# Reordered preparation, small fills masked on TensorE, bias products in row pairs, and weighting inside attention's last pass

## The diff under test

- Preparation: `tab_v` is made by one VectorE operation in place of 16 ScalarE activations; the last chunk's angles, the norm of batch 0, the moves and the transforms get another order; eight of the ten transforms and the fold of the second pair of layers go into the slot of batch 0; the cleared `v_aug` is two tensors; TensorE waits for `k_taken` at the first fills only.
- Fills of both pairs of heads: TensorE adds the mask to the diagonal blocks (identity times mask, bf16), and VectorE takes one plain maximum over all four blocks in place of four masked reductions.
- `kf` is weighted inside attention's last slot, one layer per group of heads.
- Second part: the order of the loads; the bias rows stand at partitions 0 to 2 and again at 32 to 34, so that the products of three rows come in pairs, ahead of the fp32 products; the bias product of the layers is 512 columns wide in place of 256; the loop over layers 1 to 3 is written out.

```diff
         N_CH = len(chunks)
         BANKS = (1, 3, 0, 2, 4)
-        LATE = [("transform", p) for p in range(len(BANKS))] + [("bias", lay) for lay in range(NL)]
+        LATE = ([("fold", 1)], [("transform", 2)], [("transform", 3)], [("transform", 4)], [("transform", 5)],
+                [("transform", 6)], [("transform", 7), ("transform", 8)], [("transform", 9), ("bias", 0)],
+                [("bias", 1), ("bias", 2)], [("bias", 3)])
...
@@ -541,9 +558,6 @@
                     nc.scalar.activation(tmp[:, 5], tmp[:, 4], ACT.Sin).then_inc(act_small, 1)
                     nc.scalar.activation(tmp[:, 6], tmp[:, 4], ACT.Sin, scale=0.5).then_inc(act_small, 1)
                     act.wait_ge(turn_ready, 1)
-                    for b in range(NB_):
-                        last = nc.scalar.activation(tab_v[:, :, :, b], Y, ACT.Copy, scale=float(NA * b))
-                    last.then_inc(turns, 1)
                     for a in range(NA):
...
@@ -617,30 +631,27 @@
                     self.first_tables()
                     for ci in range(4):
                         self.sines(ci)
+                    self.gamma_sums()
                     for ci in range(4, N_CH - 1):
                         self.sines(ci)
                         self.take_k(ci - 4)
                     self.take_k(3)
+                    self.take_xT(0, 0)
                     self.keep_k(0, 0, QN)
-                    self.take_xT(0, 0)
                     self.sines(N_CH - 1)
+                    self.high(0, 0)
+                    self.take_k(4)
+                    self.mid(0, 0)
+                    self.take_k(5)
+                    self.high(0, 1)
                     act.wait_ge(t_loaded, 16 * 6)
-                    self.take_k(4)
-                    self.high(0, 0)
-                    self.take_k(5)
                     self.take_transform(0, 0)
-                    self.take_transform(0, 1)
-                    self.mid(0, 0)
+                    self.mid(0, 1)
                     self.take_k(6)
                     self.keep_k(1, 0, QN - 1)
-                    self.high(0, 1)
-                    self.mid(0, 1)
-                    self.take_transform(0, 2)
-                    self.take_transform(0, 3)
+                    self.take_transform(0, 1)
                     self.take_k(7)
                     self.keep_k(1, QN - 1, QN)
-                    self.gamma_sums()
-                    self.take_transform(0, 4)
                 def take_xT(self, n, par):
...
@@ -788,14 +799,21 @@
                     ts(T1, ER, phase[:, 4:5], None, ALU.mult)
                     stt(TH, SN, phase[:, 5:6], T1, ALU.mult, ALU.add)
+                def wide_angles(self):
+                    shape = [P, LP * D, NB_]
+                    self.tt(tab_v[:, :, :, :].rearrange("p l h b -> p (l h) b"),
+                            tmp[:, 2].rearrange("p l h -> p (l h)").unsqueeze(2).to_broadcast(shape),
+                            steps[:, :].unsqueeze(1).to_broadcast(shape), ALU.mult)
...
@@ -864,28 +880,28 @@
                 def begin(self):
                     self.coefficients()
-                    for ci in range(N_CH):
+                    self.wide_angles()
+                    for ci in range(N_CH - 1):
                         self.angles(ci)
                     self.tables_of(0)
+                    self.angles(N_CH - 1)
                     self.tables_of(1)
                     self.layer_norm(0, 0)
                     for ci in range(2, 5):
                         self.tables_of(ci)
-                    self.move_k(0, 0, QN)
-                    self.fold_k(0, 1)
                     dve.wait_ge(k_put, QN)
                     self.apply_norm(0, 0)
                     self.head_rows()
                     self.tables_of(5)
+                    self.move_k(0, 0, QN)
+                    self.rest(0, 0)
+                    self.fold_k(0, 1)
                     self.tables_of(6)
-                    self.rest(0, 0)
+                    self.rest(0, 1)
                     self.tables_of(7)
-                    self.rest(0, 1)
+                    self.quantise()
                     self.move_k(1, 0, QN - 1)
-                    self.move_k(1, QN - 1, QN)
-                    self.fold_k(1, 3)
-                    self.quantise()
                     dve.wait_ge(v_zero, 2)
                     self.take_v(0, 0)
                     self.layer_norm(1, 1)
...
                     for g in range(G):
                         pm, pk = pv_unit(n, g)
+                        if not front:
+                            self.weigh(g)
                         for kind, i in unit_steps(g, front, back, nxt, nxt2):
+                            if kind == "fold":
+                                self.move_k(1, QN - 1, QN)
+                                self.fold_k(1, 3)
                             if kind == "fill":
                                 qb, pairs = FILL_PLAN[i]
                                 idx = g * FILLS + i
@@ -934,6 +956,11 @@
                                     dve.wait_ge(mrow_put, at(n, G, g - 1))
                                 width, stride = fill_width(qb), fill_stride(qb)
                                 out = fill_ps[idx % 2]
+                                if len(pairs) == 2:
+                                    src = out[:, :, :].rearrange("p b (a k) -> p b a k", k=stride)[:, :, 0:2, 0:width]
+                                    dst = mx[:, g % 2, :, qb].rearrange("p (b a) -> p b a", b=2)
+                                    nc.vector.tensor_reduce(dst, src, AX.X, ALU.max).then_inc(reduced, 1)
+                                    continue
                                 dve.nop(nofuse=True)
                                 for a, pr in enumerate(pairs):
...
@@ -988,11 +1015,15 @@
                                 nc.vector.tensor_tensor(x1[:, :, :], misc_ps[:, :].rearrange("p (c d) -> p c d", c=C),
                                                         xr[:, 1 - par], ALU.add).then_inc(out_taken, 1)
+                def weigh(self, lay):
+                    if lay == 0:
+                        dve.wait_ge(f_taken, len(BANKS) * LP)
+                    w12 = w_bc[:, lay, :].unsqueeze(1).to_broadcast([P, 12, D])
+                    nc.vector.tensor_tensor(kf[:, lay], kf[:, lay], w12, ALU.mult).then_inc(weighted, 1)
                 def after(self):
-                    dve.wait_ge(f_taken, len(BANKS) * LP)
...
@@ -1052,32 +1083,27 @@
                     for ci in range(5):
                         self.products(ci)
                     pe.wait_ge(early_loaded, 16 * N_EARLY)
-                    pe.wait_ge(t_loaded, 16 * 6)
                     self.misc("xT", 0, 0, 0, 0)
-                    self.products(5)
                     pe.wait_ge(wqk_ready, 1)
                     pe.wait_ge(xT_taken, 1)
                     self.misc("qk", 0, 0, 0, 0)
-                    self.transform(0, 0)
-                    self.transform(0, 1)
-                    self.products(6)
+                    self.products(5)
                     self.wait_taken(("qk", 0, 0))
                     self.misc("qk", 1, 0, 1, 0)
-                    self.transform(0, 2)
-                    self.transform(0, 3)
-                    self.products(7)
-                    self.transform(0, 4)
+                    pe.wait_ge(t_loaded, 16 * 6)
+                    self.transform(0, 0)
+                    self.products(6)
                     self.wait_taken(("qk", 0, 1))
                     pe.wait_ge(abs_done, 2)
                     pe.wait_ge(set_up, 2)
                     mm(misc_ps[:, 0:2], ones[:, :], gsum[:, 0:2], start=True, stop=True).then_inc(gamma_ps, 1)
+                    self.transform(0, 1)
+                    self.products(7)
                     pe.wait_ge(gamma_taken, 1)
                     self.misc("v", 0, 0, 0, 0)
                     self.was = ("v", 0, 0)
                     pe.wait_ge(weights_ready, 1)
                     pe.wait_ge(loaded, 16 * N_LOADS)
-                    pe.wait_ge(k_taken, N_CH)
                 def wait_taken(self, was):
...
@@ -1138,13 +1164,21 @@
                             pe.wait_ge((even_pos, odd_pos)[par], 64)
                     if back or idx >= 2:
                         pe.wait_ge(reduced, at(n, G * FILLS, idx - 1))
+                    else:
+                        pe.wait_ge(k_taken, N_CH - 1 + idx)
                     width, stride = fill_width(qb), fill_stride(qb)
                     out = fill_ps[idx % 2]
                     for a, pr in enumerate(pairs):
                         for b in range(2):
                             rows = slice(b * HALF_ROWS, b * HALF_ROWS + ROW_MAX)
                             last = mm(out[:, b, a * stride:a * stride + width], qs[par][rows, 2 * g + pr, qb * P:(qb + 1) * P],
-                                      ks[par][rows, 2 * g + pr, 0:width], start=True, stop=True)
```

(109 more changed lines are left out.)

20 lines of the change are left out of this document (8 added, 12 removed).

## The program it belongs to

```python
x = L0_attn_x                                  # 16 batches, 512 tokens, 128 channels, fp32
xn = _layernorm(x, axis=-1)
x = x + _L0_attn_ref(xn, W_qkv, W_o) + _L0_ffn_ref(xn, W1, b1, W2, b2)
#   attention: 16 heads of 8, causal, scores - slopes * rel; ffn: 512 wide, relu, ternary weights
xn = _layernorm(x, axis=-1)
x = x + _L1_attn_ref(xn, ...) + _L1_ffn_ref(xn, ...)
#   _L1_attn_ref, four layers:
for i in range(NL):                            # NL, H, N = 4, 128, 32
    z = _layernorm_channels(h, ln_w[i], ln_b[i])
    #   in _s4d_layer: K = 2 * sum_n C_n exp(dtA_n l), real part, a kernel of 512 steps per channel
    y = gelu(irfft(rfft(z) * rfft(K))[..., :L] + z * D_skip)
    out = einsum('oh,bhl->bol', W, y) + bvec
    h = out[:, :H] * sigmoid(out[:, H:]) + h
#   _L1_ffn_ref: of 8 experts the one with the largest router probability, times that probability
out_all = einsum('th,ehd->ted', xt, expert_w) + expert_b
return x
```

## Where the time went without the edit

| what | value |
|---|---|
| time, median of 3 runs (lowest, highest) | 1721.21 us (1718.9, 1723.46) |
| the profiled execution: own time, span | 1716.59 us, 1714.8 us |
| busy: PE, PEld, DVE | 1418.5, 883.3, 1320.4 us |
| busy: ACT, POOL | 897.3, 817.9 us |
| first 50 us: busy PE, DVE, ACT | 0.00, 35.38, 43.38 us (ACT: 89 instructions) |
| 890 to 930 us: busy PE, DVE, ACT | 22.32, 18.01, 16.90 us |
| chain that ended last, by engine | PE 33%, DVE 7%, issue 2% |

### Its profile

How to read it: one execution, slowest core, us unless ns; L and a number is a source line. 1 busy time by engine, 2 the same in 40 slices (tenths; PEclk the granted TensorE clock), 3 DMA queues, 4 the chain that set the end, 5 groups by cost and what they waited for, 6 DMA issues and landing times. The chain is left out here.

```text
span 1714.8 us, 33889 instructions
## 1 busy us (share of the span) xinstructions
PE 1418.5 (83%) x10314; PEld 883.3 (52%) x10314; DVE 1320.4 (77%) x4575; ACT 897.3 (52%) x1773; POOL 817.9 (48%) x1227
## 2 busy tenths in 40 slices
PE   0368888888888888888883987999997987999996
PEld 0355333333333333333331445888895445888885
DVE  6876788888888888887773666888886766888886
ACT  8952555556555655555562645444442544444441
POOL 0011333333333333333321568878873568787873
PEclk9998999999999999999997888999998888999998
DMA  3020111111111111111102200000001000000001
GB/s 117 2 69 7 45 51 51 45 49 44 33 47 50 41 40 50 50 50 45 45 9 64 75 19 13 1 0 0 0 9 35 7 1 1 2 0 0 0 7 44
DMA packets 69575, 52.15 MB, mean 30 GB/s; under 512 B 9329, under 2 KB 67953, under 8 KB 69106
## 3 DMA queue, kind: packets, MB, share of 16 engines
q1 hardware_dynamic: 69490, 51.13, 10.6%
HBM read 17.02 MB, written 8.39 MB: 15 GB/s over the span
## 5 line engine op out<-in xcount | busy, mean ns | idle before, releaser
L941 DVE CUSTOM_DVE_ANT_0 fill_ps<-fill_ps,mask_bf 128x512 f32<-128x512 f32 (+3 forms) x1024 | 474.1, 521 | 68.8 <-PE fill_ps L1146 64.3
L675 ACT ACTIVATE p_sb<-tile_ps 128x1024 f32<-128x1024 f32 x320 | 327.2, 1023 | 223.9 <-PE tile_ps L1176 222.3
L520 POOL TENSOR_SCALAR_AFFINE_SELECT p_sb<-p_sb 128x256 f32<-128x256 f32 (+1 forms) x448 | 190.9, 442 | 454.6 <-ACT p_sb L675 452.7
L1193 PE MATMUL o_ps<-p_sb,v_aug 128*32 128x512 f32 (+3 forms) x2048 | 192.9, 450 | 4.0 <-POOL p_sb L520 3.8
L1844 PE MATMUL z_ps<-fold,dft 128*128 128x128 f32 x1536 | 186.3, 279 | 8.6 <-POOL fold L1458 8.6
L1844 PEld LDWEIGHTS z_ps<-fold,dft 128*128 128x128 f32 x1536 | 180.9, 196 | 9.7 <-POOL fold L1458 9.0
L1805 PE MATMUL z_ps<-ew,xmT 128*128 128x512 f32 x256 | 152.3, 680 | 28.1 <-DVE odd L1662 18.9
L1853 PE MATMUL w_ps<-wout,yg 128*128 (+1 forms) x512 | 155.1, 403 | 20.6 <-DVE h L1712 10.2
L1146 PE MATMUL fill_ps<-ks,qs 62*128 62x512 bf16 (+3 forms) x1024 | 134.7, 301 | 22.2 <-DVE mx L941 19.4
L941 DVE DVE_READ_ACCUMULATOR2_ANT mx<- 128x1 f32 x1024 | 145.1, 142 | 0.0
L1176 PE MATMUL tile_ps<-qs,ks 64*128 64x512 bf16 (+3 forms) x1024 | 126.0, 304 | 21.0 <-ACT p_sb L675 18.2
(11 more groups left out here) (188 smaller groups left out, 2831.4 us busy)
## 6 DMA issues: line engine op xcount, KB each, us to landing
qs<-parts SPq DMA_DIRECT2D x96, 128.0 KB, 2.4
ks<-parts SPq DMA_DIRECT2D x96, 128.0 KB, 2.4
x_sb<-in_x SPq DMA_DIRECT2D x16, 256.0 KB, 2.8
x_scratch<-x SPq DMA_DIRECT2D x16, 256.0 KB, 2.3
qs<-mrow SPq DMA_DIRECT2D x128, 4.0 KB
xin<-x_scratch SPq DMA_DIRECT2D x16, 128.0 KB, 2.2
xin<-x_scratch SPq DMA_DIRECT2D x32, 64.0 KB, 2.1
out<-res SPq DMA_DIRECT2D x16, 128.0 KB, 1.9
```

The lines of the kernel that those rows point to most:

```text
L520: last = nc.gpsimd.affine_select(out=blk, in_=blk, compare_op=ALU.is_ge, fill=0.0, base=0, pattern=[[0, 4 if i == 4 else 2], [way, P]], ch ...
L675: nc.scalar.activation(p_sb[:, k % 2, i], tile_ps[:, :, :], ACT.Exp).then_inc(exped, 1)
L941: last = nc.vector.tensor_tensor_reduce(src, src, mask_bf[:, qb % 2, S - width:S], 1.0, LOWEST, ALU.add, ALU.max, mx[:, g % 2, 2 * b + pr, ...
L1193: last = mm(o_ps[32 * j:32 * j + 32, i * P:S], v_aug[:, ppar, i, pk * HG + j, :], p_sb[:, pk % 2, t, b, col:col + S - i * P], start=i == 0 ...
```

## On the chip

The kernel now needs 3.2% less time.

The change made the kernel faster: 1666.43 us (median, 1663.28 to 1668.11) against 1721.36 us in the same measurement, a ratio of 0.9679, 95% interval [0.966, 0.9699]. That is 54.9 us.

A forecast was written before the change was run, and what follows sets the result against it. The prediction took TensorE and VectorE, waiting for each other, to bound attention and TensorE alone the convolution. Terms of -25, -14, -7, -10, -6 and nothing for the loop made -62 us: 1659 us, range 1630 to 1695.

The forecast's parts named there:

- -25 (attention): Small fills: TensorE gains 28 us of products, and half of its about 100 us idle time goes, 28 - 53 = -25 us.
- -14 (bias in the layers): Convolution: four 256 column bias products, 0.44 us, become two of 512 side by side, 0.22 us: -14 us over 64 turns.
- -7 (bias in the experts): Experts: the same 0.22 us saved per chunk, about half of it on the chain, -7 us.
- -10 (preparation): First 50 us: 16 ScalarE copies of about half a microsecond leave the busiest engine, less what moves into batch 0, -10 us.
- -6 (weighting): End of attention: the four weightings of 1536 elements each leave its serial end, -6 us.
- nothing for the loop: Layers of the second part: the unrolled layer loop was priced at nothing.
- VectorE's relief: Small fills: two plain reductions replace eight with accumulator reads, saving some 2.35 us in each of 64 groups, 150 us.
- TensorE then stands alone as the bound: Attention after the change: TensorE alone bounds it, with four 256 column products added per group, 28 us in all.
- The strongest way to the other side: Relief frees nothing as TensorE's idle time is ScalarE's, 28 us stay whole, code fetching eats the bias gain: about 1735 us.

## Looking back

### Why the prediction was right, and where its terms were not

The forecast was 1659 us, -62 us, as a sum of -25 (attention), -14 (bias in the layers), -7 (bias in the experts), -10 (preparation), -6 (weighting) and nothing for the loop. Measured were 1666.43 us, -54.9 us. The total is nearer than its terms: attention gave more than was forecast, the bias products far less, and the loop, which was priced at nothing, gave about 6 us. That they came out near together is in part luck. The main cause of the gain is the new form of the small fills: put alone into the kernel before, mask products on TensorE and one plain maximum on VectorE took it from 1720.79 to 1686.74 us (ratio 0.981 [0.9786, 0.9834]), 34 of the 55 us.

1. Attention, 28 - 53 = -25 us. The direction was right, and by TensorE's busy and idle time both terms came out: in the fifteen steady slots it was busy for 24.3 us more and idle for 53.3 us less (103.6 to 50.3 us), and the slots took 675.0 in place of 704.0 us, -29.0 us. As prices of the two parts they were wrong, for each part tried alone gave another figure.
   - VectorE's relief was put at 150 us, by adding the duration of a reduction (458 or 323 ns) and of its accumulator read (142 ns). This addition failed. The read begins with the next reduction, and the next reduction before the last has ended: they follow each other after 0.38 and 0.25 us. The relief is 0.78 us per group, 50 us in all, and VectorE's busy time in the fifteen slots fell by 44.4 us. That the prediction took 53 us from it, by halving TensorE's idle time, was a guess. The plain maximum alone, without the products, gave 39.7 us (1681.14 us): in the fifteen slots 15 us of it are waits for a free score buffer, 16.9 to 1.7 us, and 7 us are waits for the last row maxima.
   - "TensorE then stands alone as the bound", with the products charged whole, failed too. The mask products add 31 us to its busy time, and cost 5.6 us with the plain maximum and 9.4 us with the old reductions (1720.79 to 1730.22 us). In these slots TensorE waited 33.3 us for the copies and sums ahead of its transposes; the products stand in front of these and fill the time, down to 15.6 us. Of the 53.3 us of idle time the relief took 28.1, and the products filled the rest.
   - So the sum was near by two errors that offset each other in part: 40 - 6 = 34 us in place of 53 - 28 = 25.
2. The bias products in the layers, -14 us. This term was mis-sized. The pair saves its 0.2 us where TensorE goes from one product to the next (2.36 to 2.15 us), but the inverse transform also waits for VectorE's `yc`, and the saving comes back as a wait in every second turn: 7.90 us a turn before, 7.86 us after, which makes an estimated 2.6 us over 64 turns. With the loop written out, the whole stretch of the layers took 648.7 us without the pairs and 646.8 us with them, 1.9 us less. In the whole chain VectorE's share went from 7% to 15% and TensorE's from 33% to 23%.
3. The bias products of the experts, -7 us. The 0.22 us per chunk was not there to be gained. A chunk took 2.16 us before and 2.24 us with the pair: the pair takes 0.32 us in place of 0.44 us for the two products of before, not 0.22 us as was forecast, and the fp32 products around it take 0.20 us more (1.92 in place of 1.72 us). From the start of the second part to the layers, the kernel with pairs and the loop written out took 125.4 us and the one after the whole change 126.8 us, where the same code as before took 124.7 to 128.6 us in five traces; the experts of the second group took 60.7 us in both, against 60.5 to 62.6 us in the five. Something was also overlooked: the paired rows need six row loads in place of three, 3.79 us to issue in place of 1.84 us, and the first product waits for them. The first expert sum starts 25.6 us after the first load after the whole change and 24.3 us with pairs and the loop alone, against 21.6 us before and at most 22.9 us in the others. The bias rows are still loaded behind all the batches, so that the earlier loads of `ident3` and batch 1 did not bring the first product forward. By the measured times the pairs gave 5.4 us on top of the loop (1716.07 to 1710.68 us), of which the traces show only the 1.9 us in the layers; where the rest lies stays open.
4. The loop, nothing. This term was left out without a reason. Written out alone it gave 5.7 us (ratio 0.9968 [0.9952, 0.9984]), about half of it by turn-arounds, as far as the turns show: in the second group one of them lengthened two turns by 0.51 and 0.21 us, and the next did nearly the same. The rest of the 5.7 us is not traced to a place. It made up for about half of what point 2 lacks. The pairs were tried with the loop written out only. Fetching longer code, if it costs anything, costs less than the loop did: the stretch of the layers fell from 656.5 to 648.7 us.
5. Preparation, -10 us. The FFN sum of batch 0 comes 10.9 us earlier, but 3.6 us of that belong to the small fills (177.3 us with them alone, 180.9 us before). Preparation proper gave 7.3 us, read from the traces only. ScalarE's part was right: the first sine starts at 51.68 in place of 58.34 us, 6.7 us earlier, once the 16 copies (7.15 us) are gone. The first fill starts 24.9 us earlier, 110.5 against 135.4 us, as fewer transforms and the `gsum` wait stand in front of it; then 14 us are given back in batch 0, where TensorE takes over the moved transforms and stands still for 8.9 us ahead of the transposes of batch 1's norm, which VectorE makes only later.
6. Weighting, -6 us. From the last sum of attention (`x`) to the first load of the second part it is 3.8 us (882.9 to 886.7) where all six kernels that weight at the end took 7.6 or 7.7 us, so 3.8 us were gained, read from the traces only. The four operations of 1.75 us lie in VectorE's waits of the last slot now; the last of them is over 1.5 us before `x` can start. What is left is the way of the last batch through memory: its store is issued at 883.59 us, and the first load follows at 886.70 us.

The strongest way to the other side (28 us of products whole, relief without effect, code loading) was refuted in each of its parts: the products cost 6 us, the relief gave 40, and the kernel with the longer code was 6 us faster.

### What to carry to other kernels

Price a run of identical VectorE operations by the distance of their starts in the timeline, not by mean duration plus the reads behind them. Work that is added to the busiest engine costs only what the waits right behind its place in the queue cannot take: read the waits of the next in-order instructions before charging it in full. Idle time that goes when two parts are changed together is not the price of either: try each alone. A saving of 0.2 us a turn on the busiest engine is worth little once it only lengthens the wait for the next engine (here 0.04 of the 0.2 us stayed), and a product that gets cheaper can make its neighbours dearer, so compare whole chunks, from start to start. A stage that no edit touched, read in several traces, tells how small a difference a single pair of traces can carry.

### What the runs showed of the hardware

- Two products of three rows at partitions 0 to 2 and 32 to 34, 512 columns of bf16 each, ran side by side: in all 128 pairs of the experts and the layers the second begins 3 to 6 ns after the first, and the next product starts 0.32 us after them (1162.24 to 1162.56), where a single product of 96 rows and as many columns took 0.22 us in the chain of the kernel before. The Trainium skill, "TensorE: Matmul & The Clock Gate", section "Why this matters for your kernels", says that small products on distinct row groups run concurrently; the trace agrees. Here it saved nothing in the experts, since the fp32 product after a pair and the one before the next pair took 0.53 us each in place of 0.43 us. Why is not shown.
- A masked reduction of VectorE and the accumulator read behind it overlap with the next reduction: durations of 458 + 142 ns came every 0.38 us, and 323 + 142 ns every 0.25 us.
- TensorE's granted clock at attention's end differs from execution to execution of the same code, and the time with it. In the windows from the last FFN sum to the second part it is 0.92 and 43.9 us before and with the loop written out alone, but 0.82 and 46.3 us with the loop written out and the bias pairs, although none of the three changes anything in attention. The kernels on the small fills have 0.88 and 42.5 us (relief alone), 0.76 and 46.1 us (both parts) and 0.76 and 47.8 us (products alone), and the whole change has 0.82 and 41.7 us. Ahead of it the clock is 1.00 or 0.99. So a difference of 2 or 3 us in this stretch can't be given to an edit by one trace of each, and whether the added products lower the clock here is not shown. The line of the products alone, then that of loop and pairs (stretch, length, busy times, clock, DMA):

```profile
895.70:943.50 47.80, 32.15 (x258) 12.53 (x258) 22.24 (x69) 19.54 (x22) 9.61 (x22) 0.76 0.04 12
```

```profile
884.20:930.50 46.30, 29.08 (x250) 11.87 (x250) 22.18 (x69) 19.52 (x22) 9.56 (x22) 0.82 0.05 13
```
